# Attention with a routed expert layer: expert tiles transposed by DMA in place of TensorE

### Which function is being tuned?

```python
xn = layernorm(x)                                  # x: (32, 256, 128) f32
# attention: q, k, v from xn; v gated; q, k normalised and rotated; two causal maps per head
y = concat([a1 - lam * a2, a1 + lam * a2], -1) @ Wo.T
# experts: top 2 of 8 by softmax(xn @ Wg), gates renormalised
h = relu(xn @ W1[e] + b1[e])                       # 128 -> 256
z = h @ W2[e] + b2[e]                              # 256 -> 128
out = x + y + sum over the two experts of gate[e] * z
```

### What was edited?

The two f16 halves of a tile's rows go from DRAM into the SBUF operand of the first layer by two transposing DMA transfers of 128x128, issued by SyncE. TensorE's two transposes, the PSUM region they wrote, ScalarE's copy and their two semaphores are gone. The transposed operand has six buffers (it had two, behind six of the plain rows). A tile's arrival counts 48 in place of 32. The first layer waits for that arrival itself, and the second layer for the evacuation of the tile before.

```diff
@@ -281,8 +281,7 @@
         owner = sb("owner", [1, MOST_TILES])
         owner_i = sb("owner_i", [1, TILES], I32)
         probs = [sb(f"probs{i}", [P, UW]) for i in range(RING)]
-        xg = [sb(f"xg{i}", [P, 2 * D], F16) for i in range(WR)]
-        xgT = [sb(f"xgT{i}", [P, 2 * P], F16) for i in range(2)]
+        xgT = [sb(f"xgT{i}", [P, 2 * P], F16) for i in range(WR)]
         hh = [sb(f"hh{i}", [P, HC, P], F16) for i in range(2)]
         hl = [sb(f"hl{i}", [P, HC, P], F16) for i in range(2)]
         y_sb = [sb(f"y_sb{i}", [P, D]) for i in range(YR)]
@@ -307,7 +306,6 @@
         ybank = pb("ybank", [P, 512])
         h_of = hbank[:, 0:HID].rearrange("p (c s) -> p c s", c=HC)
         y_of = ybank[:, 0:D]
-        x_of = ybank[:, :].bitcast(F16)[:, 512:512 + 2 * P]
 
         x_slots = [nc.dram_tensor(f"x_slots{g}", (GROUP_TILES[g] * P, 2 * D), F16).ap() for g in range(NG)]
         y_slots = [nc.dram_tensor(f"y_slots{g}", (GROUP_TILES[g] * P, D), F32).ap() for g in range(NG)]
@@ -358,8 +356,6 @@
         h_psum = sem("h_psum")
         relu_done = sem("relu_done")
         hl_done = sem("hl_done")
-        xT_psum = sem("xT_psum")
-        xT_done = sem("xT_done")
         y_psum = sem("y_psum")
         y_evacuated = sem("y_evacuated")
         tile_in = [sem(f"tile_in{i}") for i in range(WR)]
@@ -405,7 +401,8 @@
                 sp.sem_inc(load_begun, 1)
                 e = sp.value_load(owner_i[0:1, j:j + 1], min_val=0, max_val=NE - 1)
                 o = (j - TILE0[g]) * P
-                sp.dma_start(xg[r][:], x_slots[g][o:o + P, :]).then_inc(tile_in[r], 16)
+                for n in range(2):
+                    sp.dma_start_transpose(xgT[r][:, n * P:(n + 1) * P], x_slots[g][o:o + P, n * D:(n + 1) * D]).then_inc(tile_in[r], 16)
                 sp.dma_start(wst[r][:].bitcast(I32).unsqueeze(1), wpack[:].bitcast(I32)[:, bass.ds(e, 1), :]).then_inc(tile_in[r], 16)
 
             def store_y(j):
@@ -606,19 +603,11 @@
                                          skip_group_check=True)
                 last.then_inc(pv_done, 1)
 
-            def tile_x(j):
-                r = j % WR
-                pe.wait_ge(tile_in[r], 32 * (j // WR + 1))
-                need(pe, y_evacuated, j - 1)
-                for n in range(2):
-                    last = pe.transpose(x_of[:, n * P:(n + 1) * P], xg[r][:, n * D:(n + 1) * D], id16[:])
-                last.then_inc(xT_psum, 1)
-
             def tile_in_h(j):
                 r = j % WR
-                pe.wait_ge(xT_done, j + 1)
+                pe.wait_ge(tile_in[r], 48 * (j // WR + 1))
                 need(pe, hl_done, j)
-                xh, xl = xgT[j % 2][:, 0:P], xgT[j % 2][:, P:2 * P]
+                xh, xl = xgT[r][:, 0:P], xgT[r][:, P:2 * P]
                 for c in range(HC):
                     o = h_of[:, c, :]
                     high, low = (wst[r][:, n * HID + c * P:n * HID + (c + 1) * P] for n in (0, 1))
@@ -630,10 +619,7 @@
             def tile_out(j):
                 r = j % WR
                 pe.wait_ge(hl_done, j + 1)
-                if j < TILES - 1:
-                    pe.wait_ge(xT_done, j + 2)
-                else:
-                    pe.wait_ge(y_evacuated, j)
+                need(pe, y_evacuated, j)
                 for c in range(HC):
                     high, low = (wst[r][:, n * HID + c * P:n * HID + (c + 1) * P] for n in (2, 3))
                     pe.matmul(y_of, hh[j % 2][:, c, :], high, start=(c == 0), stop=False)
@@ -642,8 +628,6 @@
                 last.then_inc(y_psum, 1)
 
             def tiles(unit):
-                if unit in X_UNIT:
-                    tile_x(X_UNIT[unit])
                 if unit in OUT_UNIT:
                     tile_out(OUT_UNIT[unit])
                 if unit in IN_UNIT:
@@ -722,11 +706,6 @@
                 else:
                     nc.scalar.activation(dst[:], src[:], ACT.Exp).then_inc(probs_ready, 1)
 
-            def x_copy(j):
-                act.wait_ge(xT_psum, j + 1)
-                need(act, h_psum, j - 1)
-                nc.scalar.activation(xgT[j % 2][:], x_of, ACT.Copy).then_inc(xT_done, 1)
-
             def relu(j):
                 act.wait_ge(h_psum, j + 1)
                 need(act, y_psum, j - 1)
@@ -754,8 +733,6 @@
                 for u in range(UNITS):
                     exps(b, u, general)
                     unit = b * UNITS + u
-                    if unit in X_UNIT:
-                        x_copy(X_UNIT[unit])
                     if unit in IN_UNIT:
                         relu(IN_UNIT[unit])
                     if u == 3 and b < LAST:
```

### Where does the old version spend its time?

How to read it: one execution, slowest core, us unless ns; L and a number is a source line. 1 busy time by engine, 2 the same in 40 slices (tenths; PEclk the granted TensorE clock), 3 DMA queues, 4 the chain that set the end, 5 groups by cost and what they waited for, 6 DMA issues and landing times.

```text
span 921.3 us, 24194 instructions
## 1 busy us (share of the span) xinstructions
PE 791.6 (86%) x8728; PEld 384.5 (42%) x8728; DVE 684.6 (74%) x2632; ACT 493.8 (54%) x767; POOL 283.4 (31%) x295
## 2 busy tenths in 40 slices
PE   2478589988999989989999898999999999999991
PEld 1123234444444444444444444444444444444331
DVE  4588877878888877877778887766677777766743
ACT  0245255545555545545565554566666666666660
POOL 0000650046000617650121120776453310000575
PEclk9698799989999999999999999999999999999995
DMA  6600327644322424423332332553544443332122
GB/s 186 194 1 1 100 72 232 191 147 135 113 99 88 138 90 159 144 96 129 133 117 99 102 116 96 170 170 106 198 152 151 137 142 119 133 124 71 53 82 63
DMA packets 112607, 111.68 MB, mean 121 GB/s; under 512 B 13265, under 2 KB 87137, under 8 KB 112225
## 3 DMA queue, kind: packets, MB, share of 16 engines
q1 hardware_dynamic: 104290, 93.27, 30.0%
q0 software_dynamic: 8192, 16.79, 6.1%
HBM read 25.85 MB, written 33.04 MB: 64 GB/s over the span
## 4 chain that ended last, share of the span: by engine, by line
PE 38%; DVE 34%; POOL 13%; issue 11%; DMA 2%; ACT 1%; SPq 1%; POOLq 0%; DVEq 0%; ACTq 0%
PE pvbank L603 9%; POOL x_slots L798 9%; PE sbank L541 7%; PE sbank L547 5%; POOL yg L813 4%; PE misc L480 3%; DVE hl L1166 2%; DVE partial L1152 2%; PE ybank L639 2%; PE misc L519 2%; PE ybank L614 2%; DVE pvs L1125 2%; DVE proj L1006 2%; DVE y_sb L1161 2%; PE misc L490 1%
## 5 line engine op out<-in xcount | busy, mean ns | idle before, releaser
L723 ACT ACTIVATE probs<-sbank 128x1024 f32<-128x1024 f32 x384 | 391.1, 1019 | 85.7 <-PE sbank L547 85.6
L603 PE MATMUL pvbank<-probs,vw 128*32 128x256 f32 (+1 forms) x4096 | 250.7, 340 | 0.9 <-ACT probs L723 0.8
L541 PE MATMUL sbank<-idb,negb 128*128 128x256 bf16 (+1 forms) x768 | 181.1, 318 | 5.4 <-issue 5.4
L813 POOL DMA_INDIRECT yg<-y_slots,pos_i x128 | 122.7, 958 | 200.9 <-DMA y_slots<-y_sb 115.0
L733 ACT ACTIVATE hh<-hbank 128x256 f16<-128x256 f32 x156 | 59.9, 384 | 208.9 <-PE hbank L627 207.2
L798 POOL DMA_INDIRECT x_slots<-xhl,pos_i x128 | 126.7, 990 | 98.7 <-DVE pos_i L991 61.3
L547 PE MATMUL sbank<-qT,kpad 32*128 32x512 f16 x768 | 151.2, 390 | 0.0
L785 POOL TENSOR_TENSOR rstd<-vare,mhalf 128x2 f32<-128x2 f32 x32 | 22.5, 703 | 330.2 <-DVE vare L906 329.9
L603 PEld LDWEIGHTS pvbank<-probs,vw 128*32 128x32 f32 x4096 | 89.4, 109 | 59.9 <-issue 28.4
L728 ACT ACTIVATE xgT<-ybank 128x256 f16<-128x256 f16 x156 | 59.9, 384 | 86.8 <-PE ybank L614 80.9
L541 PEld LDWEIGHTS sbank<-idb,negb 128*128 128x128 bf16 x768 | 43.8, 97 | 139.8 <-issue 133.3
(11 more groups left out here) (155 smaller groups left out, 1085.0 us busy)
## 6 DMA issues: line engine op xcount, KB each, us to landing
wst<-wpack SPq DMA_DIRECT2D x156, 320.0 KB
xg<-x_slots SPq DMA_DIRECT2D x156, 64.0 KB
y_slots<-y_sb SPq DMA_DIRECT2D x156, 64.0 KB
x_slots<-zeros_h SPq DMA_DIRECT2D x2, 3264.0 KB, 14.6
out_y<-partial SPq DMA_DIRECT2D x32, 128.0 KB
x_slots<-xhl,pos_i POOLq DMA_INDIRECT x128, 2.2
yg<-y_slots,pos_i POOLq DMA_INDIRECT x128
x_slots<-zeros_h SPq DMA_DIRECT2D x1, 1984.0 KB, 11.8
```

Of the source, the lines that this page charges most:

```text
L541: pe.matmul(o, negb[:], idb[:].unsqueeze(1).to_broadcast([P, len(heads), P]), start=True, stop=False, skip_group_check=True)
L603: last = pe.matmul(pvbank[32 * r:32 * r + 32, f, kb * P:S], vw[pair(b)][:, (kb * GF + gf) * 32:(kb * GF + gf + 1) * 32], rhs, start=first, ...
L723: nc.scalar.activation(dst[:], src[:], ACT.Exp).then_inc(probs_ready, 1)
L813: pool.indirect_dma_start(yg[n % YG][:, t, k, :], None, y_slots[g], bass.IndirectOffsetOnAxis(ap=pos_i[:, k, c:c + 1], axis=0))\
```

### How long did it take before?

| | before |
|---|---|
| time, median of 3 (lowest to highest) | 924.97 us (924.3 to 926.36) |
| profiled execution: its own time, span | 923.08 us, 921.3 us |
| TensorE busy; its weight loads | 791.6 us (86%); 384.5 us |
| VectorE, ScalarE, GpSimd busy | 684.6, 493.8, 283.4 us |
| granted TensorE clock, mean | 0.958 |
| DMA: bytes moved, share of the 16 engines' time in the SyncE queue | 111.68 MB, 30.0% |
| transposes of tiles (L614), ScalarE's copies of them (L728) | 43.8 us x312, 59.9 us x156 |

### What was predicted before the run?

The prediction took TensorE to set the pace (busy 185 of 200 us from 500 to 700 us). It summed 33 + 10 - 3 = 40 us, from 925 to 885 us, range 860 to 955.

### What happened to the run time?

New time over old: 1.084, so slower.

| | before | after |
|---|---|---|
| time, median of 4 | 924.99 us (924.3 to 926.36) | 1002.55 us (1000.17 to 1007.86) |
| ratio, 95% interval | | 1.084 [1.080, 1.089] |
| profiled execution: its own time, span | 923.08, 921.3 us | 1000.17, 998.4 us |
| TensorE, VectorE, ScalarE busy | 791.6, 684.6, 493.8 us | 802.9, 685.5, 450.3 us |
| granted TensorE clock, mean | 0.958 | 0.921 |

What follows compares the result with a forecast made beforehand.

Steps and rivals of the forecast that it cites:

- the lead of four tiles: SyncE's transposing transfers: issued four tiles ahead, with tiles every 3.43 us, so about 14 us of latency is hidden.
- 3 us set off: SyncE's transposing transfers: only the first tile of each of four groups can feel their latency, costing 3 us.
- its strongest way to the slower side: SyncE's queue: a transposing pair at 5 us sets the tile period, about 1170 us; slower overall had chance 0.30.
- its formula: SyncE's queue: 156 times the pair's time beyond a 3.43 us tile period, (5 - 3.43) us, adds 245 us.
- 33 us for TensorE's transposes: TensorE, each tile's transposes: removing them saves nearly all of 0.21 us, over 156 tiles 33 us.
- 10 for a wait on VectorE that would partly go: TensorE's wait at the transposes for VectorE's evacuation moves to the second layer; 10 of 26.6 us counted as saved.
- the 26.6 us at the transposes: TensorE's transposes waited for evacuation of the output of the tile before last: 26.6 us in 41 waits.
- ScalarE's copies: ScalarE loses 156 copies, which were not holding TensorE up; no gain counted.
- The DMA engines' time: From 500 to 700 us, transfers take 0.42 of the DMA engines' time, while TensorE sets the pace.

### Why was the prediction wrong?

**The main cause.** The change made SyncE's queue the limit through most of the middle of the kernel: its share of the chain of waits that ended last rose from 1% to 42%. Issuing one transposing DMA transfer of 128x128 f16 elements holds the queue 1.23 us, against 0.32 us for the plain load of the whole tile. With two of them, and with the store right behind other transfers, SyncE's own time per tile rose from about 2.0 to 4.63 us. Tiles had come 4.53 us apart on average, and 3.4 to 3.7 us apart where nothing held TensorE up; SyncE's wait for the tiles' outputs, its slack, fell from 338 to 15 us. As an estimate from these rows, 156 times (4.63 - 2.0) is 410 us more for the queue, 72 us beyond its slack; the kernel lost 78. That the queue's time is enough was shown in the kernel before, without any transposing transfer: four idle register loads per tile on SyncE, for a period of 4.73 us (88 us beyond the slack by the same estimate), made 923.6 us into 1011.1. That it is what binds was shown in the changed kernel: with only the outputs' stores moved to ScalarE's queue, the transposing transfers as they were, it took 930.6 us in place of 1002.6. Not all of the loss is waiting: against the same kernel with plain transfers in place of the transposing ones, TensorE was idle 57.5 us longer, and 31.6 us longer at work on the same matmuls (802.9 against 771.3), at a granted clock of 0.921 in place of 0.948. The Trainium skill says in "DMA: Bandwidth & Descriptors", section Rules for kernel authors, that spreading DMAs over issuing engines brings no bandwidth and only saves the sequencer's issue time; here the saving of issue time was worth 72 us, and no run tests the bandwidth.

**The step that failed: the price of the transfers' issue.** The prediction priced the two transposing transfers by latency alone, as hidden by the lead of four tiles (about 14 us), with 3 us set off. It did not add up SyncE's time per tile. Latency was not the limit: with five tiles of lead the time was 1003.2 us (one run). Throughput was, and it used up the lead: from the issue of a tile's weights to its first layer passed 14.6 us before and 3.5 us after. The prediction did name the mechanism as its strongest way to the slower side, a queue that needs longer than a tile's period; it set the pair at 5 us with 1170 us as the time, where the pair took 2.4 us and the rest of SyncE's own work, 2.2 us, came on top. That price came out too high above all because it took 3.43 us, one of the shortest steps, for every tile's period: by its formula the measured 4.63 us would have added 187 us, where 78 were measured. It gave slower a chance of 0.30, and its range ended at 955 us, below the result. The timeline before already showed the other work of the queue (per tile 0.33 us store, 0.67 for the register load and its surroundings, 0.32 load, 0.50 to 0.56 weights), and the 338 us of slack are 2.2 us a tile. So the breaking point could have been stated: a pair above about 1.8 us holds TensorE up where tiles are 3.4 us apart, and one above about 2.5 us uses up all the slack. The pair took 2.4, and the store (0.59 in place of 0.33) and the stretch with the register load (0.96 in place of 0.67) grew with it. The slack could not all be used: with the stores on ScalarE the period was 3.82 us, inside it, and TensorE still waited 20 us for the weights.

**The compute side's gain was there, at a third of its size.** The prediction counted 33 us for TensorE's transposes, 10 for a wait on VectorE that would partly go, and 3 off: 40 us. With plain transfers in place of the transposing ones, so that the queue is no limit, the kernel took 911.1 us against 923.6: 12.5 us. Three things were off. The transposes cost 0.18 us a tile in the units compared, not 0.21: 28 us. The wait that was to shrink came back whole and more: the 26.6 us at the transposes went, but four later waits for VectorE grew from 43.3 to 75.1 us, while VectorE's work stayed the same (684.6 and 682.6 us busy). With the smaller waits counted too, among them 4 us more for ScalarE's exponentials, TensorE's waits rose by some 8 us. And the granted clock went from 0.958 to 0.948; 1% of TensorE's 771 us is an estimated 8 us. 28 - 8 - 8 is 12 us. The split is worked out from rows and no run took these terms apart.

**Right.** TensorE's waits before had none for ScalarE's copies, as the prediction said; ScalarE lost all 156 of them (493.8 to 450.3 us busy), and no run took that alone. The DMA engines' time was no obstacle: their share was 0.37 in the two middle stretches, where it had been 0.36 and 0.42.

### What carries over to other kernels?

Work moved from a compute engine to DMA lands on the queue that issues it: add up that queue's own time per iteration (every issue, register load and store, from the timeline, since it is not in the busy shares) and compare it with the period, as for any engine, with the mean one for the total and the shortest one for where it starts to hold others up. A queue that waits hundreds of microseconds for its producers has slack, and that wait is at most the budget; a lead of more tiles hides latency and never an issue time that is longer than the period. If the queue is full, first move other transfers to an engine with idle time: one store per tile on ScalarE was worth 72 us here.

### What did the runs show of the hardware?

A transposing transfer held SyncE's queue 1.09 us at least and 1.23 us in the median, with no other transfer under way as in the middle of the work, where a plain transfer of the same block took 0.32 us at best and 0.43 in the median. On the DMA engines the two cost the same: 290 us of the 16 engines' time in the queue with transposition, 286 with plain transfers. The Trainium skill states in "Advanced Engine Details and Errata", section X-Bar Transpose (TRN2), that transposing DMAs are as fast as regular ones; the engines' time here agrees, the time in the issuing queue does not.

A plain store of a tile's output took 0.59 us of the queue in the median in the changed kernel, where most were issued right behind another transfer, and 0.33 us in the kernel before, where it followed a wait: here the full queue also became a slower one.

The HBM bytes read on the page fell from 25.85 to 15.63 MB in all three kernels with transposing transfers (the changed one, that with the stores on ScalarE and that with five tiles of lead), by 156 times 64 KB, and were 25.85 MB with plain ones: in these profiles the reads of transposing transfers are missing from that count.

The granted clock fell with the waits: from 700 to 850 us it was 1.00 before and 0.89 after, of a full 2.4 GHz. With the register loads alone, and no transposing transfer, it was 0.93 in that stretch, so most of the drop came with a TensorE that waited for tiles and not with transposition. TensorE's busy time rose by 11 us with it, although 312 instructions were gone.
